# Pool's root for token 5 and the output scales of token 4 ahead of the first scatter issues

## The chip, the cores and the metric

The kernel runs on one core of one Trainium2 chip. The metric is device time in microseconds, the median of several executions. The core has five engines with queues of their own, each of which works in its written order: PE (matrix products), DVE (vector), ACT (scalar), Pool (GpSimd, which also writes the descriptors of indirect DMAs) and SP (issues plain DMAs).

## What is computed

A small vision model over 128 images of 3 x 84 x 84. Patches are embedded, pooled by local attention to four window tokens, and a class token and a class embedding token are added, so that each image has six tokens of 256 numbers. Two attention layers and two feed-forward layers follow; the last one picks one of eight experts per token:

```
h = concat([cls_tok, L0_tok(x)], axis=1)                  # 128 x 6 x 256
h = h + L0_attn(layernorm(h))                             # softmax attention with ALiBi, causal
h = h + L0_ffn(layernorm(h))                              # ternary weights, quantised input
h = h + L1_attn(layernorm(h))                             # gated recurrence over the tokens
h = h + L1_ffn(layernorm(h))                              # expert by floor(x . wr) mod 8

# L1_attn: state = state * exp(logsigmoid(gk) / 16) + v k^T;  out = state q
#          out = layernorm(out) * gamma + beta;  out = (out * silu(x @ Wg)) @ Wout
# L1_ffn:  keys = x . wr + br;  e = floor(keys) mod 8;  y = relu(x @ W1[e] + b1[e]) @ W2[e] + b2[e]
```

## The kernel before

**Layout.** The 128 images lie on the 128 partitions, and the tokens are worked off one after the other (`S` = 6: the class token is 0, the windows are 1 to 4, the class embedding is 5). `h`, the state of every token, is part of the tile `pay`. Its row for a token holds the normalised `h3` (256), `h3` itself (256) and the row's number in the output (1).

**Order.** There is no scheduler. `ORDER` gives for each engine a list of steps `KIND.i`, where `i` is a token, window or patch, and each engine's block calls `step(kind, i)` in that order. Steps of different engines are tied by semaphores only. An engine that waits for one of them holds everything that stands behind in its list.

**The steps around the change**, for a token `t`, by kind:

- First layer. PE's S4 multiplies the attention output by `w_out`; DVE's S4a adds it to `hb` to give `h1` and takes its moments. Pool's **S4a** (L762, L763, L835) makes the root `rs_h` and from it the quantisation scale `rsq`; Pool's **S4b** (L838) adds the feed-forward bias into `hb`. DVE's S4b quantises, PE's S5 and S6 turn and multiply, DVE's S6 (L1558) makes `h2` and its moments (L1320, L1323).
- Second attention. Pool's **S6** (L762, L763, L842) makes the root of `h2` and `nrs`, its negative. PE's S7 turns `h2`, S8a, S8d, S8c and S8b multiply it by `w_gk1`, `w_vg1`, `w_gk2` and `w_qk1`. ACT's S8d (L691, L692, L694), which needs `nrs`, takes the results of S8d, and S8c, S8b, S9a and S9b follow. ACT's S9a (L697) is the gate. DVE's S8 (L1565, L1567) makes the gate's argument, G1 the scores (L1329, L1330).
- Pool's **G3a** (L848) multiplies the values `vd` of all earlier tokens by the gate, the decay. DVE's G3b weighs them (L1371) and folds them (L1378) into `o`; G2a takes the moments of `o`, called `y` here. Pool's **G3b** (L853, L854, L855) forms two products of the token's gate with `gamma` and `beta`, the output scales; Pool's **G2** (L762, L763) is the root of `y`. DVE's G2b (L1599, L1601) makes the final `xh`.
- PE's S10 turns `xh` (L914), ACT's S10 (L675) copies it, PE's S11 multiplies by `w_out1` (L908). DVE's S11a (L1605) adds it to give `h3` with its moments and the key; Pool's **S11** (L762, L763) is the root of `h3`; DVE's S11b (L1612) writes the normalised row.
- PE's **F.n** are `n` products of constants into an unused bank (L1032), each of which shows as two records in the trace. They fill waits.

**Sorting by expert.** When tokens 1 to 3 have their `h3`, DVE computes a slot in DRAM for each of their rows (Q1, Q3). Pool's **Q4.0** and **Q4.1** (L867, three operations each) compare these slots with a row of numbers and give one-hot columns, with which PE gathers the first two expert tiles. Pool's **Q5.0** to **Q5.2** (L872) each issue an indirect DMA that scatters 128 rows to `sorted_rows`. After the lists come the keys of tokens 4 and 5, two more scatters (L886), five for rows that spill over (L890), and twelve expert tiles of 128 rows. SP loads rows for the third tile once all five scatters have landed. The first two tiles take their rows from PE's gather.

`rstd` is the pair of operations that most of Pool's steps consist of, an addition (L762) and, after a wait for it, a power of -0.5 (L763).

Of the kernel before, what the change touches and what calls it, by code (L numbers as in the profile page):

```python
# [49 lines left out]
F = 1024  # L50
# [64 lines left out]
S1b.1 RS.19 CP.23 RA.20 RS.20 CP.24 CP.25 RA.21 CP.26 RS.21 S4b.1 S4a.1 RA.22 CP.27 RA.23 RS.22 CP.28 RS.23 RA.24 CP.29 RS.24 W4.1 S6.1 RA.25 RS.25  # L115
CP.30 G3b.1 S1b.2 S1a.2 RA.26 G2.1 RS.26 RM.2 W0.2 CP.31 W2.2 RA.27 CP.32 RS.27 S11.1 RA.28 RS.28 S4a.2 S4b.2 CP.33 RA.29 RS.29 RA.30 CP.34 CP.35
RA.31 S6.2 RS.30 RS.31 W4.2 S1a.3 E3.0 S1b.3 RA.32 RS.32 G3b.2 RA.33 G2.2 RS.33 RA.34 RA.35 RM.3 W0.3 RS.34 S11.2 RS.35 W2.3 S4a.3 S4b.3 S6.3 G3b.3
G2.3 W4.3 S1a.4 S1b.4 S11.3 S1a.5 S1b.5 S4b.4 S4a.4 S6.4 Q4.0 S4a.5 Q4.1 S4b.5 Q5.0 G3a.4 Q5.1 G3b.4 S6.5 Q5.2 G2.4 G3a.5 G3b.5 S11.4 G2.5 S11.5
""",
    "pe": """  # L120
XT.0 P1.0 CA.0 XT.1 CB.0 XT.2 CA.1 CB.1 XT.3 Z3.0 XT.4 CA.2 HT.0 CB.2 KV.0 S1.0 CA.3 XT.5 S2a.0 CB.3 S2b.0 HT.1 CA.4 XT.6 CB.4 HT.2 KV.1 CA.5 XT.7
# [8 lines left out]
S2b.3 HT.31 CA.34 S10.2 CB.34 KV.31 CA.35 HT.32 CB.35 KV.32 HT.33 S11.2 S3.3 KV.33 HT.34 S4.3 E0.0 W1.3 KV.34 E1.0 HT.35 S5.3 W2.3 S6.3 E1.1 KV.35  # L130
E1.2 S7.3 E1.3 S8a.3 S8d.3 S8c.3 S8b.3 E2.0 E2.1 E2.2 E2.3 W3.3 F.1 W4.3 F.2 W5a.3 F.1 W6.3 F.1 S10.3 W5b.3 S11.3 S1.4 W7.3 S2b.4 S2a.4 F.3 X1.0 F.1
X2.0 F.7 S1.5 F.1 S2b.5 S2a.5 F.8 S3.4 F.1 S4.4 F.33 S5.4 F.7 S6.4 S3.5 Q2.0 F.1 S7.4 S4.5 S8a.4 S8d.4 S8c.4 S8b.4 S5.5 F.3 S6.5 F.16 S7.5 F.1 S8a.5
S8d.5 S8c.5 S8b.5 F.2 S10.4 F.7 S11.4 F.41 S10.5 F.1 S11.5
""",
    "dve": """
BS.0 XH.0 BS.1 XH.1 Z3.0 S1.0 BS.2 XH.2 BS.3 XH.3 BS.4 XH.4 BS.5 S2a.0 S2b.0 A1.0 C1a.0 BS.6 A2.0 C1b.0 Z5.0 A3.0 XH.5 Z4.0 BS.7 XH.6 XH.7 S4a.0 BS.8
# [1651 lines left out]
```

## Time and profile before

| | us |
|---|---|
| median of 3 runs | 443.74 |
| lowest, highest | 443.52, 445.02 |
| the profiled execution | 444.76 |
| its span in the trace | 442.9 |
| PE busy | 424.8 (96%) |
| PE weight loads busy | 334.0 (75%) |
| DVE busy | 279.6 (63%) |
| Pool busy | 197.6 (45%) |
| ACT busy | 153.3 (35%) |

All times in the trace count from the span's start. Busy shares count an engine's instructions, PE's fillers among them. The trace leaves 1.9 us of the profiled execution outside the span.

### The profile page before, as it was taken

The numbers are of one execution on the slowest core, as the hardware profiler recorded it, in microseconds if no ns is written. First come the engines' busy times: TensorE is split into PE (matmuls) and PEld (weight loads), VectorE is DVE, ScalarE is ACT, GpSimd is POOL, SyncE is SP. The second block draws the span as 40 slices with busy tenths as digits, with TensorE's granted clock in tenths as the row PEclk, the third lists the DMA queues.
The fourth block names the chain that finished last, engine by engine and source line by source line (L and its number), as shares of the span: only waits on it lengthen the run. The fifth ranks groups of instructions, "written<-read, shape, count | busy, mean of one in ns | idle before, by whom it ended". The sixth has DMA issues, their size and how long they took to land.

```text
span 442.9 us, 7161 instructions
## 1 busy us (share of the span) xinstructions
PE 424.8 (96%) x2325; PEld 334.0 (75%) x2325; DVE 279.6 (63%) x663; ACT 153.3 (35%) x413; POOL 197.6 (45%) x315
## 2 busy tenths in 40 slices
PE   8999999999999999999999989999879999999994
PEld 7777677667777766766667677796569999999994
DVE  0323853696788949987896998896776723242421
ACT  2344355466445464544644612003130112121211
POOL 2465476258656657464735342216982240101011
PEclk9999999999999999999999998999969999999998
DMA  8999995130000000004100369006100196389990
GB/s 321 379 274 208 178 213 203 33 154 1 1 2 1 0 0 2 1 1 156 63 1 0 97 207 317 0 2 202 49 24 1 50 296 208 121 285 348 362 306 12
DMA packets 36641, 56.28 MB, mean 127 GB/s; under 512 B 5055, under 2 KB 27807, under 8 KB 36608
## 3 DMA queue, kind: packets, MB, share of 16 engines
q1 hardware_dynamic: 33648, 52.39, 38.0%
q0 software_dynamic: 1376, 1.98, 1.3%
q10 hardware_dynamic: 1584, 1.50, 1.1%
q8 instruction: 18, 0.29, 0.3%
q14 instruction: 15, 0.12, 0.1%
HBM read 50.54 MB, written 7.48 MB: 131 GB/s over the span
## 4 chain that ended last, share of the span: by engine, by line
PE 78%; DVE 13%; POOL 5%; issue 3%; ACT 1%; POOLq 0%; DVEq 0%; ACTq 0%
PE pConv L985 16%; PE pKV L908 16%; PE pM L1272 9%; PE pM L908 8%; PE pXm L971 3%; PE pXm L1032 3%; PE pHT L914 3%; PE pXm L1259 2%; PE pHT L1259 2%; PE pXl L1259 2%; PE pConv L1259 2%; PE pXm L945 2%; PE pT L914 2%; DVE prod L1329 1%; DVE att L1330 1%
## 5 line engine op out<-in xcount | busy, mean ns | idle before, releaser
L985 PE MATMUL pConv<-cwT,xTm 128*128 128x256 f32 x288 | 74.1, 380 | 0.8 <-ACT vecT L617 0.7
L908 PE MATMUL pKV<-la_wkv,xhT 128*128 128x512 f32 x144 | 67.8, 593 | 0.0
L985 PEld LDWEIGHTS pConv<-cwT,xTm 128*128 128x128 f32 x288 | 50.6, 190 | 11.1 <-issue 6.0
L787 POOL TENSOR_TENSOR red_sum<-red_sum,pe_sb 128x256 f32<-128x256 f32 x32 | 24.6, 768 | 39.3 <-ACT pe_sb L595 39.3
L896 POOL DMA_INDIRECT out<-kv x12 | 11.7, 972 | 68.2 <-DVE kv L1733 68.2
L908 PEld LDWEIGHTS pKV<-la_wkv,xhT 128*128 128x128 f32 x144 | 26.1, 189 | 19.3 <-issue 18.2
L776 POOL COPY xp<-arena 128x588 f32<-128x588 f32 x36 | 28.1, 781 | 24.7 <-PE pXl L971 18.9
L1032 PEld LDWEIGHTS pXm<-w_qkv,cst 128*128 128x128 f32 x276 | 35.1, 201 | 1.9 <-issue 1.4
L1272 PE MATMUL pM<-arena,kv 128*128 128x256 f32 x160 | 36.2, 379 | 0.0
L1032 PE MATMUL pXm<-w_qkv,cst 128*128 128x128 f32 x276 | 36.2, 285 | 0.0
L601 ACT ACTIVATE xhT<-pHT,vecT 128x128 f32<-128x128 f32 x72 | 29.1, 457 | 17.4 <-PE pHT L914 11.1
L614 ACT COPY kv<-pKV 128x512 f32<-128x512 f32 x36 | 21.1, 585 | 36.4 <-PE pKV L908 36.4
L1272 PEld LDWEIGHTS pM<-arena,kv 128*128 128x128 f32 x160 | 29.6, 190 | 3.6
L1383 DVE BATCH_NORM_STATS2 bnp<-pe_sb 128x6 f32<-128x256 f32 x36 | 15.0, 416 | 27.5 <-ACT pe_sb L595 27.2
L1388 DVE TENSOR_SCALAR pe_sb<-pe_sb,mvp,rsp 128x256 f32<-128x256 f32 x36 | 19.4, 539 | 19.5 <-POOL rsp L763 19.0
L1723 DVE TENSOR_SCALAR kv<-pXm,kv 128x128 f32<-128x128 f32 x24 | 7.3, 346 | 35.8 <-PE pXm L1259 35.8
L586 ACT COPY xTm<-pXm 128x512 f32<-128x512 f32 x36 | 21.2, 589 | 19.9 <-PE pConv L985 12.0
L723 ACT ACTIVATE kv<-pXl,kv 128x128 f32<-128x128 f32 x24 | 7.5, 363 | 56.4 <-PE pXl L1259 56.4
L675 ACT COPY xT<-pT 128x256 f32<-128x256 f32 x24 | 9.0, 374 | 49.3 <-PE pT L921 24.9
L595 ACT COPY pe_sb<-pConv 128x256 f32<-128x256 f32 x36 | 13.5, 374 | 29.5 <-PE pConv L985 29.5
L971 PEld LDWEIGHTS pXm<-cst,xp 128*128 128x128 f32 x144 | 17.8, 141 | 7.5 <-issue 5.3
L763 POOL TENSOR_TENSOR rsp<-rsp,mhalf 128x1 f32<-128x1 f32 x36 | 21.6, 601 | 3.0
(324 smaller groups left out, 907.7 us busy)
## 6 DMA issues: line engine op xcount, KB each, us to landing
arena<-in_L_ffn_W SPq DMA_DIRECT2D x22, 1024.0 KB, 6.8
arena<-in_x SPq DMA_DIRECT2D x6, 1764.0 KB, 9.1
sorted_rows<-kv SPq DMA_DIRECT2D x1, 3078.0 KB, 26.1
kv<-in_L_ffn_b SPq DMA_DIRECT2D x13, 128.0 KB, 4.7
kv<-sorted_rows ACTq DMA_DIRECT2D x10, 128.5 KB, 4.7
kv<-sorted_rows SPq DMA_DIRECT2D x10, 128.0 KB, 5.1
arena<-in_L_ffn_W SPq DMA_DIRECT2D x2, 512.0 KB, 5.2
w_qkv<-in_L_attn_W_qkv SPq DMA_DIRECT2D x1, 768.0 KB, 11.1
```

Of the source, the lines that this page charges most:

```text
L586: a.copy(xTm[:, i % 2, :], pXm[0:P, :]).then_inc(s["xm_ready"], 1)
L601: ins = a.activation(xhT[:, k, :], pHT[:, k * P:(k + 1) * P], ACT.Identity, scale=vecT[:, 4 + k:5 + k], bias=vecT[:, 6 + k:7 + k])
L763: return g.tensor_tensor(dst, dst, mhalf[:, 0:dst.shape[1]], ALU.pow)
L776: g.tensor_copy(xp[:, i % 2, :].rearrange("p (r w) -> p r w", w=PS), strip[:, b, :, col:col + PS]).then_inc(s["xp_ready"], 1)
L787: g.tensor_tensor(red_sum[:, :], red_sum[:, :], src, ALU.add).then_inc(s["red_added"], 1)
L908: ins = pe.matmul(dst, lhs(k), w[:, k, n0:n1], start=(k == 0), stop=(k == KC - 1))
L914: ins = pe.transpose(dst_bank[:, at + k * P:at + (k + 1) * P], src[:, k * P:(k + 1) * P], ident)
L971: ins = pe.transpose(dst, xp[:, i % 2, c * P:c * P + k], ident)
L985: ins = pe.matmul(pConv[:, 0:C], l, cwT[0:k, c, :], start=(c == 0), stop=(c == NCH - 1))
L1032: pe.matmul(pXm[:, 0:P], ident, w_qkv[:, 0, 0:P], start=True, stop=True)
L1259: ins = pe.matmul(hid[pair][:, (c % 2) * P:(c % 2 + 1) * P], w1p[b][k][:, c * P:(c + 1) * P], xsT[b % 2][:, k * P:(k + 1) * P], start=(k = ...
L1272: ins = pe.matmul(yb[b % 2][:, 0:C], hT[:, c, :], w2p[b][c], start=(c == 0), stop=(c == FC - 1))
```

## The change

Only the order of steps in two lists changes. In Pool's list, behind S6.4, the root and bias of token 5 (S4a.5, S4b.5) come ahead of the first columns. The root of its `h2` (S6.5) comes ahead of token 4's output scales (G3b.4). Q4.1 goes behind the root of token 4's `y` (G2.4). The three scatter issues Q5.0, Q5.1 and Q5.2 go to the end, among the last roots. In PE's list a pair of fillers in front of S10.4 is left out, and seven behind it become ten. Every operation is still there, apart from one filler more in all.

```diff
     "pool": """
 ...
-G2.3 W4.3 S1a.4 S1b.4 S11.3 S1a.5 S1b.5 S4b.4 S4a.4 S6.4 Q4.0 S4a.5 Q4.1 S4b.5 Q5.0 G3a.4 Q5.1 G3b.4 S6.5 Q5.2 G2.4 G3a.5 G3b.5 S11.4 G2.5 S11.5
+G2.3 W4.3 S1a.4 S1b.4 S11.3 S1a.5 S1b.5 S4b.4 S4a.4 S6.4 S4a.5 S4b.5 Q4.0 G3a.4 S6.5 G3b.4 G2.4 Q4.1 G3a.5 G3b.5 S11.4 Q5.0 G2.5 Q5.1 S11.5 Q5.2
     "pe": """
 ...
-S8d.5 S8c.5 S8b.5 F.2 S10.4 F.7 S11.4 F.41 S10.5 F.1 S11.5
+S8d.5 S8c.5 S8b.5 S10.4 F.10 S11.4 F.41 S10.5 F.1 S11.5
```

Pool's queue before, from the second root of token 5's first layer (`rsq`) to the root of its `h2` (`nrs`):

```order
264 L835 TENSOR_SCALAR rsq<-rs_h,qscale 128x1
265 L867 TENSOR_SCALAR kv<-kv 128x128 x3
266 L838 TENSOR_TENSOR hb<-pay,bc_f_bias 128x256
267 L872 DMA sorted_rows<-pay,sloti 1536x513
268 L848 TENSOR_TENSOR vd<-vd,xh 128x1024
269 L872 DMA sorted_rows<-pay,sloti 1536x513
270 L853 TENSOR_TENSOR hb<-hb,pay 128x256
271 L854 TENSOR_TENSOR pay<-hb,bc_gamma 128x256
272 L855 TENSOR_TENSOR hb<-hb,bc_beta 128x256
273 L762 TENSOR_SCALAR rs_h<-mv_h 128x1
274 L763 TENSOR_TENSOR rs_h<-rs_h,mhalf 128x1
275 L842 TENSOR_SCALAR nrs<-rs_h 128x1
```

The same place in Pool's queue now:

```order
263 L835 TENSOR_SCALAR rsq<-rs_h,qscale 128x1
264 L838 TENSOR_TENSOR hb<-pay,bc_f_bias 128x256
265 L867 TENSOR_SCALAR kv<-kv 128x128 x3
266 L848 TENSOR_TENSOR vd<-vd,xh 128x1024
267 L762 TENSOR_SCALAR rs_h<-mv_h 128x1
268 L763 TENSOR_TENSOR rs_h<-rs_h,mhalf 128x1
269 L842 TENSOR_SCALAR nrs<-rs_h 128x1
270 L853 TENSOR_TENSOR hb<-hb,pay 128x256
271 L854 TENSOR_TENSOR pay<-hb,bc_gamma 128x256
272 L855 TENSOR_TENSOR hb<-hb,bc_beta 128x256
```

The root of `h2` stands directly behind the decay (L848), and neither an issue (L872) nor the scales are in front of it.

Pool's queue now, from the root of token 4's `y` to its end; `rs_h` at 280 is the root of token 4's `h3`, at 286 that of token 5's:

```order
273 L762 TENSOR_SCALAR rs_y<-mv_y 128x1
274 L763 TENSOR_TENSOR rs_y<-rs_y,mhalf 128x1
275 L867 TENSOR_SCALAR kv<-kv 128x128 x3
276 L848 TENSOR_TENSOR vd<-vd,xh 128x1280
...
281 L763 TENSOR_TENSOR rs_h<-rs_h,mhalf 128x1
282 L872 DMA sorted_rows<-pay,sloti 1536x513
283 L762 TENSOR_SCALAR rs_y<-mv_y 128x1
284 L763 TENSOR_TENSOR rs_y<-rs_y,mhalf 128x1
285 L872 DMA sorted_rows<-pay,sloti 1536x513
286 L762 TENSOR_SCALAR rs_h<-mv_h 128x1
287 L763 TENSOR_TENSOR rs_h<-rs_h,mhalf 128x1
288 L872 DMA sorted_rows<-pay,sloti 1536x513
```

The second columns stand in front of the decay for token 5, and an issue each in front of the last two roots, where none of them stood before.

PE's queue around the last two outputs:

```order
 L908 MATMUL pM<-w_qk,xT 128x512 x2
-L1032 MATMUL pXm<-w_qkv,cst 128x128 x2
-L914 MATMUL pT<-cst,xh 128x128 x2
-L1032 MATMUL pXm<-w_qkv,cst 128x128 x7
+L914 MATMUL pT<-cst,xh 128x128 x2
+L1032 MATMUL pXm<-w_qkv,cst 128x128 x10
 L908 MATMUL pM<-w_out,xT 128x256 x2
```

The turn of token 4's output follows token 5's products directly, with ten fillers behind it.

## Rows read from the trace of the kernel before

**Rows 1.** Chain that ended last: start us, length us, what.
```profile
321.56 1.07 POOL sorted_rows L872
...
323.70 0.50 DVE xh L1601
...
324.94 2.99 PE pXm L1032 x14
327.92 1.71 PE pM L908 x4
329.63 9.42 PE pXm L1032 x82
```

**Rows 2.** Waits, 285 to 443 us, PE: us in total, times, longest.
```profile
PE pT L914 <- DVE xh L1601: 4.2, 1, 4.2
```

**Rows 3.** Timeline of Pool: start us, us, instruction [idle before].
```profile
303.54 2.17 POOL L867 TENSOR_SCALAR kv<-kv 128x128 f32<-128x128 f32 x3
...
310.30 2.28 POOL L872 DMA_INDIRECT sorted_rows<-pay,sloti  x1 [0.18 <-issue]
312.60 2.37 POOL L848 TENSOR_TENSOR vd<-vd,xh 128x1024 f32<-128x1024 f32 x1
315.15 2.29 POOL L872 DMA_INDIRECT sorted_rows<-pay,sloti  x1 [0.18 <-issue]
317.47 0.74 POOL L853 TENSOR_TENSOR hb<-hb,pay 128x256 f32<-128x256 f32 x1
...
319.80 0.23 POOL L762 TENSOR_SCALAR rs_h<-mv_h 128x1 f32<-128x1 f32 x1
...
325.05 3.89 POOL L848 TENSOR_TENSOR vd<-vd,xh 128x1280 f32<-128x1280 f32 x1 [1.45 <-ACT xh L697]
...
331.48 1.94 POOL L763 TENSOR_TENSOR rs_h<-rs_h,mhalf 128x1 f32<-128x1 f32 x1
...
348.21 1.09 POOL L886 DMA_INDIRECT sorted_rows<-pay,sloti  x1 [5.17 <-DVE sloti L1678]
```

**Rows 4.** Timeline of DVE, 305 to 340 us.
```profile
309.61 1.85 DVE L1329 TENSOR_TENSOR prod<-k,q 128x1280 f32<-128x1280 f32 x1
...
315.08 1.49 DVE L1371 TENSOR_TENSOR prod<-vd,att 128x1280 f32<-128x1280 f32 x1 [0.89 <-POOL vd L848]
...
319.47 0.18 DVE L1323 BATCH_NORM_AGGREGATE mv_y<-bn_y 128x2 f32<-128x6 f32 x1
321.15 0.48 DVE L1565 SCALAR_TENSOR_TENSOR xh<-pT,rs_h,bc_bgk 128x256 f32<-128x256 f32 x1 [1.50 <-POOL nrs L842]
...
324.44 1.75 DVE L1329 TENSOR_TENSOR prod<-k,q 128x1536 f32<-128x1536 f32 x1
...
329.74 0.42 DVE L1605 TENSOR_TENSOR pay<-pM,pay 128x256 f32<-128x256 f32 x1 [1.75 <-PE pM L908]
...
331.25 1.75 DVE L1371 TENSOR_TENSOR prod<-vd,att 128x1536 f32<-128x1536 f32 x1
...
337.98 0.48 DVE L1601 SCALAR_TENSOR_TENSOR xh<-xh,rs_y,hb 128x256 f32<-128x256 f32 x1 [0.53 <-POOL rs_y L763]
```

**Rows 5.** Timeline of ACT: the gate of token 4, and the first operation of token 5.
```profile
310.30 0.40 ACT L697 ACTIVATE xh<-xh 128x256 f32<-128x256 f32 x1
...
321.07 0.47 ACT L691 ACTIVATE pay<-pM,nrs 128x256 f32<-128x256 f32 x1 [5.62 <-POOL nrs L842]
```

**Rows 6.** Timeline of PE: S8d.5, and the output product of token 5.
```profile
315.08 1.98 PE L908 MATMUL pM<-w_vg,xT 128*128 128x512 f32 x4
...
339.73 1.13 PE L908 MATMUL pM<-w_out,xT 128*128 128x256 f32 x4 [0.24 <-ACT xT L675]
```

**Rows 7.** Stretches: length, busy PE PEld DVE ACT POOL, PEclk, DMA, GB/s.
```profile
262.00:265.00 3.00, 1.39 (x7) 1.15 (x8) 2.75 (x8) 0.37 (x1) 0.96 (x3) 1.00 0.89 282
265.00:269.00 4.00, 3.97 (x15) 2.90 (x15) 1.94 (x6) 1.18 (x3) 2.25 (x5) 0.57 1.07 361
323.00:330.00 7.00, 5.75 (x23) 5.40 (x24) 4.51 (x5) 2.33 (x7) 5.44 (x4) 0.52 0.10 38
```

## Prediction

> **What bounds the kernel now.** The page's busy shares put PE at 96%, which misleads here, because PE also runs products of constants whose results nobody reads (kind `F`). So the view to start from is the chain that ended last. From 302 to 324 us it is Pool, then one operation of DVE, and then PE to the end [rows 1]. Among Pool's pieces is a scatter issue at 321.56, and behind it stood the root for token 4's output, so that DVE's last operation of token 4's `y` could only start at 323.70. The table of waits says what this cost PE: 4.2 us [rows 2]. Pool's own timeline shows why it is late: its order puts two scatter issues of 2.28 and 2.29 us, two groups of one-hot columns and the decay ahead of the root of token 5's `h2` at 319.80 [rows 3], for which ACT had waited 5.62 us [rows 5]. The reader is to see there that Pool has no idle time between 303.5 and 319.8: it is a full queue in a bad order, not a late input.
>
> Behind this stretch twelve expert tiles run back to back on PE. DVE works on the slots before that, and both start from token 5's output. So the question is how much earlier token 5's `y` is turned on PE. In the profile that happens when PE's 41 fillers end, 329.63 + 9.42 = 339.05 us [rows 1], with DVE's part done 0.6 us before (337.98 + 0.48) [rows 4].
>
> **Part 1: S4a.5 and S4b.5 ahead of the first columns.** They stood between and behind groups of one-hot columns; such a group is three operations and 2.17 us [rows 3]. They now follow token 4's root directly and end by about 307. DVE comes to the result only behind its own S8.4, so I count no gain there. One side effect: `hb` (L838) no longer runs just ahead of the first issue, beside the start of DVE's product L1329, which took 1.85 us for 1280 elements where a product of the same shape took 1.49 at 315.08 [rows 4]. I put 0.36 us to this, a gain on DVE.
>
> **Part 2: the decay G3a.4 without an issue in front.** It waits for ACT's gate, ready at 310.30 + 0.40 = 310.7 [rows 5]. Pool is free by about 309.2 (307 and one group of columns). It was at 312.60 behind the issue [rows 3]. It starts at 310.75, and its 2.37 us end at about 313.5, allowing for the end of DVE's product at 311.1. DVE's row at 315.08 had waited 0.89 [rows 4], so DVE itself was free at 314.19, now 0.36 earlier: its product starts at about 313.8. That is 1.3 us earlier, and the wait for Pool is gone.
>
> **Part 3: S6.5, the root of `h2`, ahead of the gains.** This is the largest term. It began at 319.80 [rows 3], and ACT went on at 321.07 [rows 5]: 1.2 us, of which two operations, all that the roots of `y` and `h3` have, are 0.9. Its input is ready at 313.8, but DVE's product starts at the same moment and reads two operands from SBUF. Two rows show what Pool does then: a root (L763) took 1.94 us at 331.48 under DVE's product of 331.25 to 333.00 [rows 3, 4], and the decay took 3.89 us at 325.05, with its first 1.1 us under the product of 324.44, against 2.37 x 1280/1024 = 2.96. So Pool stands while that product runs. The root is then done at 313.8 + 1.49 + 1.2 = 316.5 rather than 321.0. The next in line is PE's own product, which ends at 315.08 + 1.98 = 317.06 [rows 6]. So ACT starts on token 5 at 317.1, not 321.07. The Trainium skill (SBUF — State Buffer, Who interferes with whom) states this as an exclusive lock for the whole instruction, whoever is first. By that rule the root could also go first and be done at 315.1; since 317.06 follows anyway the sum is the same here, though not in the rival on the lock below.
>
> **Part 4: token 4's output.** DVE's product at 313.8 is followed by fold and moments; from 315.08 to 319.47 + 0.18 they were 4.57 us, so now to 318.4. Then come S8.5 (it began at 321.15 [rows 4], a wait for Pool that is gone) and the first half of G2b.4, by their three rows' length of 0.4 to 0.5 each some 1.3 us, to 319.7. Pool meanwhile does the gains (317.47 to 319.80 in the profile [rows 3], 2.3 us; now from 316.5, to 318.8) and the root of `y` (0.9), done at 319.7 with no issue in front. The final operation starts at 319.8 to 320.4; I take 320.1 against 323.70 [rows 1], 3.6 us earlier. PE turns `xh` at 320.65 after idling some 1.05 us (its products of token 5, the last of which follow the row of [rows 6] and don't move, end at 319.6) instead of 4.2 [rows 2].
>
> **Part 5: the clock.** In the profile the granted clock has a mean of 0.52 from 323 to 330 us [rows 7], that is 6.7 us at the level of 1.2 GHz, behind a wait of 4.2 us. There 14 fillers took 2.99 us and the output's four matmul records 1.71 us [rows 1], against 14 x 9.42/82 = 1.61 and 1.13 us [rows 6] at full clock. With a wait of 1.05 us I expect no fall. The nearest row is not far off, though: a stretch with 1.39 us of PE busy in 3.00 was followed by 4 us with a mean of 0.57, 3.4 us of them at the lower level [rows 7]. Expected: turn at 320.65, ten fillers (20 rows, 2.3 us) up to 323.3, output 1.13 us, ended at 324.4 rather than 329.63. The three more fillers cost nothing that matters, since DVE comes for the output only at 324.65 (part 6).
>
> **Part 6: DVE's chain to token 5's `y`.** The scores of token 5 were at 324.44; `k` from ACT now allows 321.1. To `pay` at 329.74 it took 5.30, of which 1.75 was a wait for PE [rows 4]: 3.55 are left, 324.65. Then 1.51 to the product (331.25), then 6.73 to the last operation (337.98, in it 0.53 of waiting for Pool's root), then 0.48. Without new waits `y` is ready at 321.1 + 3.55 + 1.51 + 6.73 + 0.48 = 333.4. PE's fillers end at 324.4 + 9.4 = 333.8.
>
> **Part 7: what Pool now owes.** The work that was pulled aside has to be done somewhere. From 319.7 Pool has the second columns (2.2 us, of which one part stands under DVE's 1.75 us product), then the decay (2.8 to 2.96): done at about 326.8, where DVE wants it at 326.15. That is a new wait of 0.65, between 0 and 1.3. DVE's product of 1.75 us comes next, and under it Pool stands; then gains 2.3 and token 4's `h3` root 0.9, ready at 331.7 against DVE at 331.45: 0.3. Then the first scatter issue stands ahead of the root for token 5's `y`. An issue took 2.28, 2.29 and 1.07 us [rows 1, 3], the long ones beside DVE's products. This one lies under moments, so I take 1.07 plus 0.2: Pool is free at 333.0, where the root is wanted at 332.75: 0.25. The issue could cost 0 to 1.5. Sum 1.2 us: `y` at 334.6, the turn at 334.65. The second issue lies in Pool's idle time before token 5's `h3` moments; the third is over by about 341.5, and Pool was idle for 5.17 us before the fourth [rows 3], which now comes at about 343.9, so later scatters don't move. All that follows moves as a block.
>
> **The sum.** 339.05 to 334.65 is 4.4 us, or 4.3 after the last PE record's overlap. The bounds are 5.2 (only the fillers hold, 333.8) and 2.5 (decay 1.3, root 0.3 and issue 1.5 all at their upper values, 336.5), where rival (a) takes over; the forecast's own range stops at 3.4. The profiled execution took 444.76 us, 1.0 over the median of 443.74 and near the slowest run, 445.02. If the other runs lose less to the low clock than this one, the block gains less against them: 440.5 by the profile, 439.4 by the median; I take 439.9. A measurement tells a change from none at 0.3%, 1.3 us.
>
> **Rivals.** (a) **Pool is only late at another place.** If Pool's gains take the shared access ahead of DVE's last product, up to 0.7 us each, and the first issue runs under DVE's work at 2.28, `y` comes at 336 to 337: gain 2 to 3, 441 to 442.3. For it: the decay that is now tight. Against: in the profile Pool's small operations stood under DVE's product, not the other way. (b) **The clock falls later.** PE waits about 0.9 us before the last turned `y`, then 0.24 for ACT. If the clock falls there for 3.4 us as in [rows 7], PE loses 1.7 us with the slot work behind it: 441.6. (c) **No change**: `y` of token 5 isn't what sets the end, or the profiled wait is absent in the timed runs. Against: PE's 4.2 us wait has no other cause; 443.7. (d) **Slower**: rival (a) grows until PE waits over 2 us before the last turned `y`, and the clock then stays low as from 323 to 330 us. Half of 6.7 us is 3.4 lost in slot work and first tile, against 2.4 gained: +1.0, 444.7. It is decided by PE's wait ahead of the last turned `y`: 4.2 us was enough for it before, the 1 us that I expect is far from that.
>
> **How the numbers follow.** Forecast 0.70 (438.3 to 441.3); (a) 0.13; (b) 0.07; (c) 0.07; (d) 0.03. Range 438.3 to 442.0, which leaves out (c), (d) and the upper ends of (a). Faster by over 0.3% (under 442.4): 0.88; within 0.3%: 0.08; slower: 0.04.
>
> **What would show it.** Right: ACT's `pay` L691 of token 5 at 317.1; PE's wait near 320 about 1 us, clock 1.00 from 319 to 334; DVE's last L1601 near 334; a gap of under 1.5 us before the last turned `y`. Wrong: a low clock after 320 or 334; Pool's decay L848 (1280) ending after 327.5; an issue of over 2 us between `rs_h` and `rs_y` near 332; unequal distance from the last output product to the end.

## The result and the profile after

The changed kernel took 440.29 us (median of 6 runs, 439.30 to 440.89), the kernel before in the same comparison 444.10 us (6 runs, 443.52 to 445.02). The ratio is 0.9908 with a 95% interval of 0.989 to 0.9926, which is 4.1 us less (the two medians alone lie 3.8 us apart). The forecast was 439.9 us. Gains below go by the ratio too, unless spans are named. The profiled execution took 440.39 us with a span of 438.6, where that of before had 442.9.

Pool's timeline after (start us, length us, instruction, and in brackets the idle time before it), the place of [rows 3]:

```profile
310.98 2.50 POOL L848 TENSOR_TENSOR vd<-vd,xh 128x1024 f32<-128x1024 f32 x1 [1.78 <-ACT xh L697]
314.08 1.38 POOL L762 TENSOR_SCALAR rs_h<-mv_h 128x1 f32<-128x1 f32 x1 [0.60 <-DVE mv_h L1323]
315.55 0.57 POOL L763 TENSOR_TENSOR rs_h<-rs_h,mhalf 128x1 f32<-128x1 f32 x1
...
319.83 3.56 POOL L867 TENSOR_SCALAR kv<-kv 128x128 f32<-128x128 f32 x3
323.36 2.89 POOL L848 TENSOR_TENSOR vd<-vd,xh 128x1280 f32<-128x1280 f32 x1
326.21 0.82 POOL L853 TENSOR_TENSOR hb<-hb,pay 128x256 f32<-128x256 f32 x1
327.11 2.12 POOL L854 TENSOR_TENSOR pay<-hb,bc_gamma 128x256 f32<-128x256 f32 x1
...
331.29 1.24 POOL L872 DMA_INDIRECT sorted_rows<-pay,sloti  x1 [0.40 <-issue]
332.63 0.23 POOL L762 TENSOR_SCALAR rs_y<-mv_y 128x1 f32<-128x1 f32 x1
```

The root of token 5's `h2` now begins at 314.08 instead of 319.80, and Pool waits for others (1.78 and 0.60 us) where it had been full. Its first operation takes 1.38 us, up to 315.46, with DVE's product beside it up to 315.38. The second columns pay for their new place: 3.56 us instead of 2.25, with DVE's score product beside them.

DVE and PE after, the same columns, the places of [rows 4] and [rows 1, 2, 6]:

```profile
313.91 1.47 DVE L1371 TENSOR_TENSOR prod<-vd,att 128x1280 f32<-128x1280 f32 x1
...
319.83 0.48 DVE L1601 SCALAR_TENSOR_TENSOR xh<-xh,rs_y,hb 128x256 f32<-128x256 f32 x1
...
321.05 1.76 DVE L1329 TENSOR_TENSOR prod<-k,q 128x1536 f32<-128x1536 f32 x1 [0.30 <-ACT k L683]
...
324.63 0.42 DVE L1605 TENSOR_TENSOR pay<-pM,pay 128x256 f32<-128x256 f32 x1
...
325.65 0.89 DVE L1608 CUSTOM_DVE_ANT_0 o<-pay,bc_wr 128x256 f32<-128x256 f32 x1
...
326.47 2.18 DVE L1371 TENSOR_TENSOR prod<-vd,att 128x1536 f32<-128x1536 f32 x1
...
333.65 0.48 DVE L1601 SCALAR_TENSOR_TENSOR xh<-xh,rs_y,hb 128x256 f32<-128x256 f32 x1 [0.54 <-POOL rs_y L763]
```

```profile
320.37 0.44 PE L914 MATMUL pT<-cst,xh 128*128 128x128 f32 x2 [0.71 <-DVE xh L1601]
320.64 2.40 PE L1032 MATMUL pXm<-w_qkv,cst 128*128 128x128 f32 x20
322.87 1.03 PE L908 MATMUL pM<-w_out,xT 128*128 128x256 f32 x4
323.74 9.32 PE L1032 MATMUL pXm<-w_qkv,cst 128*128 128x128 f32 x82
334.19 0.44 PE L914 MATMUL pT<-cst,xh 128*128 128x128 f32 x2 [1.13 <-DVE xh L1601]
...
335.09 1.13 PE L908 MATMUL pM<-w_out,xT 128*128 128x256 f32 x4 [0.24 <-ACT xT L675]
```

The same two turns in the trace of before, and DVE's L1608 there:

```profile
324.25 0.69 PE L914 MATMUL pT<-cst,xh 128*128 128x128 f32 x2 [4.19 <-DVE xh L1601]
...
338.88 0.38 PE L914 MATMUL pT<-cst,xh 128*128 128x128 f32 x2
```

```profile
330.75 0.56 DVE L1608 CUSTOM_DVE_ANT_0 o<-pay,bc_wr 128x256 f32<-128x256 f32 x1
```

PE's wait ahead of token 4's turned `y` is 0.71 us instead of 4.19, the four matmuls behind the fillers take 1.03 us, and the wait of 1.75 us in front of DVE's `pay` at 324.63 is gone. The last `y` is turned at 334.19 instead of 338.88, 4.7 us earlier; 0.4 of that is lost again on the way to the end (442.9 - 338.88 = 104.0 before, 438.6 - 334.19 = 104.4 after).

The stretches of the profile after: length, busy PE, PEld, DVE, ACT, POOL, then the granted clock, DMA share and GB/s.

```profile
319.00:323.00 4.00, 3.29 (x25) 2.64 (x24) 3.52 (x6) 3.03 (x8) 3.88 (x4) 1.00 0.00 0
323.00:330.00 7.00, 7.00 (x62) 6.90 (x61) 6.86 (x8) 0.00 (x0) 6.85 (x5) 1.00 0.01 2
330.00:334.00 4.00, 3.06 (x28) 2.87 (x26) 3.29 (x6) 0.00 (x0) 3.12 (x6) 1.00 0.17 66
```

The clock stays at its upper level (2.4 GHz) from 319 to 334 us, through both waits, where the mean from 323 to 330 had been 0.52 [rows 7].

**How to read the times below.** The changed kernel was timed again twice, each time beside other kernels:

> The changed kernel once more, on the chip of the three kernels beside it. 0.991 of the time before, 440 us; the turn of token 5's y within 0.3 us of 334.2. If the gain were a matter of the chip, the ratio would leave 0.989 to 0.993.

> The changed kernel, as the measure on this chip for the three beside it: 440 us, ratio 0.991. Its executions should fall into two groups 0.9 to 1 us apart, by a mean clock of 0.996 and more or of 0.994 and less (a stretch at half clock near 266 us, far ahead of the changed part).

Measured: 439.64 us, ratio 0.9904 (0.9887 to 0.992), and 440.58 us, ratio 0.9922 (0.9908 to 0.9937). So the gain is not one of a chip. The 17 executions of the changed kernel do fall into two groups: 439.3 to 439.85 us where the mean clock was 0.996 or more (8 of them), 440.2 to 441.27 at 0.995 or less (9). What separates them in the three profiles is a stretch far ahead of the change: from 262 to 270 us the granted clock is 0.79 in the profiled execution of the result and 1.00 in that of either repetition, and DVE's score product of token 4 starts at 309.77 there and at 308.88 and 308.78 in the repetitions. The fourteen other executions have no profile, so for them only the mean clock speaks. So the kernel's median depends on how its few executions fall, by up to 1 us, and profiles are compared below with those of the same early clock: spans of 442.9 (before) and 438.6 with the low stretch, and 437.6 or 437.7 (the changed kernel) without.

### The profile page after: what moved, and what is told of

Its sections match the earlier page's. It is cut to its first block, busy times and chain, and to the rows that moved or that the text cites. A ratio compares the mean times of both kernels' runs of the same rounds, so it can differ in the third digit from the quotient of the medians.

```text
span 438.6 us, 7165 instructions
## 1 busy us (share of the span) xinstructions
PE 422.3 (96%) x2327; PEld 331.4 (76%) x2327; DVE 280.8 (64%) x663; ACT 153.5 (35%) x413; POOL 197.4 (45%) x315
## 4 chain that ended last, share of the span: by engine, by line
PE 72%; DVE 17%; DMA 4%; issue 2%; SPq 2%; ACT 1%; POOL 1%; DVEq 0%; POOLq 0%; ACTq 0%
PE pKV L908 16%; PE pConv L985 15%; PE pM L1272 9%; PE pM L908 8%; DMA kv<-in_L_ffn_ternary_weight 4%; PE pXm L971 3%; PE pHT L914 3%; PE pXm L1259 2%; PE pXl L1259 2%; PE pHT L1259 2%; PE pConv L1259 2%; DVE prod L1329 2%; DVE att L1330 2%; DVE o L1378 2%; PE pT L921 2%
## 5 line engine op out<-in xcount | busy, mean ns | idle before, releaser
L1032 PE MATMUL pXm<-w_qkv,cst 128*128 128x128 f32 x278 | 34.5, 276 | 0.0
L1032 PEld LDWEIGHTS pXm<-w_qkv,cst 128*128 128x128 f32 x278 | 33.4, 193 | 1.4 <-issue 1.0
```

The costliest lines, as they stand in the source:

```text
L1032: pe.matmul(pXm[:, 0:P], ident, w_qkv[:, 0, 0:P], start=True, stop=True)
```

## Experiments

**The issues alone.** Before with its three issues at their new places; columns, roots, scales and fillers as before:

```diff
-Q4.0 S4a.5 Q4.1 S4b.5 Q5.0 G3a.4 Q5.1 G3b.4 S6.5 Q5.2 G2.4 G3a.5 G3b.5 S11.4 G2.5 S11.5
+Q4.0 S4a.5 Q4.1 S4b.5 G3a.4 G3b.4 S6.5 G2.4 G3a.5 G3b.5 S11.4 Q5.0 G2.5 Q5.1 S11.5 Q5.2
```

> The kernel before with one part of the change alone: the three scatter issues go to their new places at the end (one ahead of token 5's y root, one ahead of its last root, one behind). Columns, scales and roots keep their old order, and PE keeps its old fillers. Theory A (the issues are what made Pool late; the order of roots and scales is secondary): Pool loses 5.6 us of issues from its full stretch, token 5's h2 root is ready at about 318.9, token 4's last y operation starts at 320.5, and token 5's y is ready at 334.2, since no second group of columns runs against the decay: 440.2, ratio 0.991. Rival B (the order of the roots is what counts, as my part 3 has it as the largest term): ACT's start on token 5 is worth most, and with the root behind the scales the gain is 2 us or less, 442.2.

Measured: 440.69 us, ratio 0.9924 (0.9904 to 0.9945): 3.4 us. The profiled execution has the low early stretch and a span of 439.4, 3.5 under that of before and 0.8 over that of the changed kernel. On Pool and DVE:

```profile
309.78 0.74 POOL L838 TENSOR_TENSOR hb<-pay,bc_f_bias 128x256 f32<-128x256 f32 x1
311.17 2.91 POOL L848 TENSOR_TENSOR vd<-vd,xh 128x1024 f32<-128x1024 f32 x1 [0.65 <-ACT xh L697]
```

```profile
310.01 1.86 DVE L1329 TENSOR_TENSOR prod<-k,q 128x1280 f32<-128x1280 f32 x1
...
314.51 1.61 DVE L1371 TENSOR_TENSOR prod<-vd,att 128x1280 f32<-128x1280 f32 x1
...
320.48 0.48 DVE L1601 SCALAR_TENSOR_TENSOR xh<-xh,rs_y,hb 128x256 f32<-128x256 f32 x1
...
334.39 0.55 DVE L1601 SCALAR_TENSOR_TENSOR xh<-xh,rs_y,hb 128x256 f32<-128x256 f32 x1 [0.54 <-POOL rs_y L763]
```

Token 4's product comes 0.6 us later than with the whole change, and 0.7 remain at the last `y`. Some 0.2 of that was there already when DVE began token 4's gate (L1565 at 307.13, against 306.93 with the whole change). Theory A holds: the issues are at least four fifths of the gain.

**The root ahead of the scales alone.** Before with one exchange:

```diff
-Q5.1 G3b.4 S6.5 Q5.2 G2.4
+Q5.1 S6.5 G3b.4 Q5.2 G2.4
```

> The kernel before with one exchange alone: token 5's h2 root (S6.5) ahead of token 4's scales (G3b.4), issues where they were. Theory A: ACT starts at 318.8 instead of 321.1, but the root of token 4's y still stands behind the third issue, its last operation comes at 323.5 instead of 323.7, and token 5's scores come behind that: gain 0.2 us, 443.9. Rival B (ACT's start decides): gain 2 us, 442.1.

Measured: 444.42 us beside 444.32, ratio 1.0005 (0.9993 to 1.0017). No gain. The trace shows why:

```profile
320.60 1.30 POOL L872 DMA_INDIRECT sorted_rows<-pay,sloti  x1 [0.17 <-issue]
321.98 0.24 POOL L762 TENSOR_SCALAR rs_y<-mv_y 128x1 f32<-128x1 f32 x1
```

```profile
322.97 0.48 DVE L1601 SCALAR_TENSOR_TENSOR xh<-xh,rs_y,hb 128x256 f32<-128x256 f32 x1 [2.02 <-POOL rs_y L763]
```

DVE's last operation of token 4 now waits 2.02 us for the root of `y`, which still stands behind the third issue; it had waited 1.22 us before. The root of `h2` came earlier, and the next root took its place. (This profile lacks the early low stretch, so its waits can be set beside those of before, but its start times can't.)

**The scales ahead of the root, in the changed kernel.** The exchange taken back:

```diff
-G3a.4 S6.5 G3b.4 G2.4
+G3a.4 G3b.4 S6.5 G2.4
```

> The changed kernel with token 4's scales (three operations, 2.2 us) back ahead of token 5's h2 root; everything else as changed. Theory A: the root comes at 318.5 instead of 316.5, ACT starts at 318.5 instead of 317.2, but DVE's own fold and moments end at 318.4 to 318.7 anyway, so that token 5's scores start only 0.4 us later: 440.6, 0.1% slower than the changed kernel. Rival B: the 1.3 us by which ACT starts later all come out at the end, 441.5.

Measured: 439.6 us, ratio 0.9898 (0.9881 to 0.9915), beside 0.9904 for the changed kernel on the same chip; the span is 437.7 in both profiles, both without the early low stretch. The start of ACT did move, from 316.32 in that profile of the changed kernel to 316.96:

```profile
316.96 0.47 ACT L691 ACTIVATE pay<-pM,nrs 128x256 f32<-128x256 f32 x1 [2.52 <-POOL nrs L842]
```

```profile
317.45 0.47 DVE L1565 SCALAR_TENSOR_TENSOR xh<-pT,rs_h,bc_bgk 128x256 f32<-128x256 f32 x1
```

ACT waits for Pool again, but DVE comes to the gate of token 5 (L1565) only when its moments are done, at 317.45, and does not wait. No worth of the exchange can be measured in either surrounding.

**The first columns ahead of token 5's root, in the changed kernel.**

```diff
-S4a.5 S4b.5 Q4.0 G3a.4
+Q4.0 S4a.5 S4b.5 G3a.4
```

> The changed kernel with the first columns (2.2 us) back ahead of token 5's first-layer root and bias: it takes back the first exchange alone. Pool was idle for 1.30 us before that root and for 1.78 before the decay in the trace of the changed kernel, so the columns should fit ahead of the root and the decay still start at 311.0: no change, 440.2 (theory A). Rival: the root comes 1.1 us later and token 5's quantisation, ffn product and h2 with it: 0.5 to 1 us slower, 441.

Measured: 440.21 us, ratio 0.9918 (0.9903 to 0.9933), beside 0.9922 for the changed kernel on that chip. No change that the times can show, as theory A has it: in that profile the decay starts behind 3.23 us of idle time, all of it for ACT's gate.

```profile
310.43 2.51 POOL L848 TENSOR_TENSOR vd<-vd,xh 128x1024 f32<-128x1024 f32 x1 [3.23 <-ACT xh L697]
```

The trace does show a small price. This profile lacks the early low stretch, and its span is 438.0 against 437.6 and 437.7; the bias (L838) now runs from 306.48, and DVE's L1567 beside it took 0.80 us instead of 0.42.

So neither of the two exchanges of a root has a share in the gain that the times can show. What is left beside the issues, 0.7 to 0.8 us, was found by subtraction; no run moves it alone. The rows of the run with the issues alone say where part of it lies. Pool still waited 0.65 us for ACT ahead of the decay, so the second columns did not make the decay late there. But they had pushed the bias to 309.78, and DVE's score product took 1.86 us behind it, where it takes 1.49 in the changed kernel.

**An issue in the gap ahead of the decay.** The changed kernel with one issue moved:

```diff
-Q4.0 G3a.4 S6.5 G3b.4 G2.4 Q4.1 G3a.5 G3b.5 S11.4 Q5.0 G2.5
+Q4.0 Q5.0 G3a.4 S6.5 G3b.4 G2.4 Q4.1 G3a.5 G3b.5 S11.4 G2.5
```

> The changed kernel with the first scatter issue put into Pool's idle 1.78 us ahead of the decay (at 309.3), instead of ahead of the root of token 5's y. By length it fits (an issue took 0.97 to 1.24 us where DVE ran no product of two SBUF operands). Theory A (Pool and DVE lock each other out): DVE's score product starts at 309.8, so either the issue takes over 2 us and the decay starts at 311.5 or later, or the product starts later; token 4's product comes 0.3 to 0.8 us later and the time is 440.6. Rival (an idle gap is free): 440.0, or 0.1 better.

Measured: 439.91 us, ratio 0.991 (0.9895 to 0.9924), beside 0.9922 for the changed kernel. The two theories lie 0.6 us apart, which is within this interval; what decides is the trace. The rival is right and my theory wrong for this case:

```profile
309.13 1.24 POOL L872 DMA_INDIRECT sorted_rows<-pay,sloti  x1 [0.19 <-issue]
310.73 2.50 POOL L848 TENSOR_TENSOR vd<-vd,xh 128x1024 f32<-128x1024 f32 x1 [0.36 <-ACT xh L697]
```

```profile
309.52 1.49 DVE L1329 TENSOR_TENSOR prod<-k,q 128x1280 f32<-128x1280 f32 x1
```

The issue began 0.4 us ahead of DVE's product and took 1.24 us, and the product kept its 1.49 us too. In [rows 3, 4] the issue of 310.30 began inside DVE's product of 309.61 and took 2.28. So in the row above, the only one of its kind, an issue that was already running was not held, nor did it hold the product. The issues that began under a product, two in [rows 3] and one at 315.73 in the run with the filled wait below, ended 0.9 to 1.1 us behind the product's end.

**Another tail.** The changed kernel with three moves at once: the second columns go behind the root of token 5's `y`, the root of token 4's `h3` (S11.4) goes ahead of token 5's scales (G3b.5), and the second issue goes behind the last root:

```diff
-G2.4 Q4.1 G3a.5 G3b.5 S11.4 Q5.0 G2.5 Q5.1 S11.5 Q5.2
+G2.4 G3a.5 S11.4 G3b.5 Q5.0 G2.5 Q4.1 S11.5 Q5.1 Q5.2
```

> The changed kernel with Pool's tail in another order: second columns behind the root of token 5's y, token 4's h3 root ahead of token 5's scales, second issue behind the last root. In the trace of the changed kernel the columns took 3.56 us because DVE's score product held them, the decay ended at 326.25 and DVE's key product and weighing took 0.89 and 2.18 us where they had 0.56 and 1.75. If that is Pool and DVE holding each other up, the decay ends at 325.6, both of DVE's products are back at their old length, token 5's y is ready 0.8 us earlier and the time is 439.5. If these lengths have another cause, there is no gain (440.3). If the columns are now too late for PE's gather, 1 us is lost (441.3).

> The kernel with the second columns behind the root of token 5's y once more, beside the changed kernel on one chip. In runs of the same early clock it should be 0.7 us under the changed kernel (437.0 against 437.7 us of span in the first pair): ratio to the kernel before 0.989, 439.4 us.

Measured: 439.35 us, ratio 0.9896 (0.9879 to 0.9913), and 439.49 us, ratio 0.9893 (0.9878 to 0.9907), against 0.9904 and 0.9922 of the changed kernel beside them. Split by mean clock, its 9 executions took 438.68 to 438.93 us at 0.996 and more (3) and 439.32 to 439.92 below (6), where the changed kernel's groups begin at 439.3 and 440.2: in neither group do the two kernels overlap. Spans: 437.0 against 437.7 without the early low stretch, 437.5 against 438.6 with it. From the second of the two, which has that stretch as the profile of the result does:

```profile
325.56 0.39 DVE L1608 CUSTOM_DVE_ANT_0 o<-pay,bc_wr 128x256 f32<-128x256 f32 x1
325.88 1.75 DVE L1371 TENSOR_TENSOR prod<-vd,att 128x1536 f32<-128x1536 f32 x1
...
332.65 0.49 DVE L1601 SCALAR_TENSOR_TENSOR xh<-xh,rs_y,hb 128x256 f32<-128x256 f32 x1 [0.54 <-POOL rs_y L763]
```

```profile
321.31 4.18 POOL L848 TENSOR_TENSOR vd<-vd,xh 128x1280 f32<-128x1280 f32 x1 [1.67 <-ACT xh L697]
325.74 0.30 POOL L762 TENSOR_SCALAR rs_h<-mv_h 128x1 f32<-128x1 f32 x1 [0.25 <-DVE mv_h L1323]
326.12 1.94 POOL L763 TENSOR_TENSOR rs_h<-rs_h,mhalf 128x1 f32<-128x1 f32 x1
```

DVE's two operations are back from 0.89 and 2.18 us to 0.39 and 1.75, and the last `y` comes 1.0 us earlier (332.65 against 333.65). Now it is Pool's small root that stands under DVE's product (1.94 us), where nobody waits for it. This version beats both kernels, by 0.7 to 1.1 us over the changed one in like executions.

Which of the three moves does it was not tested, and the rows don't speak for the columns alone. In the run with the issues alone no columns stand ahead of this decay either, and the decay ended at 326.31; but the scales followed it directly, and L1608 took 0.80 us and the product 2.27. So the exchange of S11.4 with G3b.5, which keeps the scales out of DVE's way, has a part in it at the least.

**The clock.** Before, Pool unchanged, with PE kept busy through its wait:

```diff
-S8b.5 F.2 S10.4 F.7 S11.4 F.41
+S8b.5 F.18 S10.4 F.7 S11.4 F.41
```

> The kernel before, Pool unchanged, with 18 fillers instead of 2 in front of the turn of token 4's y: PE is kept busy through the wait of 4.2 us. Theory A says that the wait costs twice, once as a late y and once by the low clock behind it: the clock then stays at 1.00 from 319 to 334, the seven fillers take 1.6 us, the output 1.1, DVE's wait of 1.75 us for it goes away, and token 5's y is turned at about 336.8 instead of 339.05: gain 2.1 us, 442.0. Rival C (the low clock costs nothing since DVE's chain sets the end): 444.1. Rival D (the fillers themselves are in the way): 0.3 us slower.

Measured: 443.96 us beside 444.32, ratio 0.9984 (0.9973 to 0.9994), 12 runs. A gain, but 0.7 us instead of 2.1.

```profile
328.58 0.42 DVE L1605 TENSOR_TENSOR pay<-pM,pay 128x256 f32<-128x256 f32 x1
329.60 0.80 DVE L1608 CUSTOM_DVE_ANT_0 o<-pay,bc_wr 128x256 f32<-128x256 f32 x1
330.33 2.27 DVE L1371 TENSOR_TENSOR prod<-vd,att 128x1536 f32<-128x1536 f32 x1
```

```profile
309.76 1.97 POOL L838 TENSOR_TENSOR hb<-pay,bc_f_bias 128x256 f32<-128x256 f32 x1
```

The clock stayed up and DVE's wait for PE of 1.75 us is gone, as expected. PE still waited 1.25 us there, and the granted clock was 1.00 from 319 to 334. But without its wait DVE meets Pool's scales: 0.80 and 2.27 us instead of 0.56 and 1.75, 0.8 us given back. In this execution another 0.6 us went ahead of it all: Pool's `hb` took 1.97 us under DVE's product, where in the profile of before `hb` had come first and DVE had waited. Whether that was so in the other eleven executions can't be seen. The 1.75 us are not paid in every execution either. In the profile of the run with the root first, where PE's list is that of before, PE waited 4.15 us at the same place, the mean clock from 323 to 330 us was 0.76 instead of 0.52, and DVE waited half as long for PE:

```profile
328.14 0.42 DVE L1605 TENSOR_TENSOR pay<-pM,pay 128x256 f32<-128x256 f32 x1 [0.89 <-PE pM L908]
```

So about 0.7 of the change's 4.1 us (0.3 to 1.2 by the interval) could have been had by the clock alone.

**Fillers.** The changed kernel with PE's old fillers, and with half of the 41:

```diff
-S10.4 F.10 S11.4 F.41
+F.2 S10.4 F.7 S11.4 F.41
```

> The changed kernel with PE's old fillers: 2 ahead of token 4's turned y and 7 behind, instead of 0 and 10. The two take 0.46 us of a wait of 0.7; the output of token 4 comes 0.7 us earlier, but DVE comes for it only at 324.63, and the 41 fillers end 0.7 us earlier, so that PE waits 1.8 us before the last turned y rather than 1.1. Theory A: no change within 0.2 us, 440.3. Rival: that longer wait lets the clock fall, and PE's work behind it costs 1 to 1.7 us more, 441.5.

```diff
-S10.4 F.10 S11.4 F.41
+S10.4 F.10 S11.4 F.20
```

> The changed kernel with 20 instead of 41 fillers ahead of the last turned y: PE idles from about 328.3 to 334.2. Theory A: the clock falls to 0.50 near 331 to 332 and stays there past 337; the turn takes 0.2 us longer, token 5's output product 0.9 and the gathers behind it up to 1.5: 442 to 443. Rival (fillers do nothing, DVE's chain alone sets the end): 440.3.

Measured: 440.36 us, ratio 0.9898 (0.9882 to 0.9914), for the old fillers, with a span of 438.5: no change. And 442.0 us, ratio 0.9938 (0.9919 to 0.9957), for 20: 1.6 us over the old fillers beside it by the medians, and 1.9 over the changed kernel by the spans of the profiles with the low early stretch (440.5 against 438.6), with `y` ready at the same time.

```profile
334.24 0.69 PE L914 MATMUL pT<-cst,xh 128*128 128x128 f32 x2 [6.04 <-DVE xh L1601]
...
335.39 2.08 PE L908 MATMUL pM<-w_out,xT 128*128 128x256 f32 x4
337.26 2.61 PE L1224 MATMUL pT<-kv,pay 128*128 128x128 f32 x12
```

After 6.04 us of waiting the output product took 2.08 us instead of 1.13. The mean clock from 334 to 340 us was 0.54. A wait of 1.43 us there (old fillers) brought no such thing.

## Why the prediction was right, and where its steps were not

The forecast of 439.9 us and its range hold, and so does the chain of reasons: Pool's full queue set token 4's `y`, the end moved with the last turned `y`, and the slots and tiles behind it moved nearly as a block. That the sum's 4.3 us is also what the spans show (442.9 to 438.6) is partly luck: the last turn came 0.5 us earlier than forecast (334.19 for 334.65), and the block behind it lost 0.4. Point by point:

- **Part 1.** Pool's times came as reckoned (end of S4b.5 at 306.98 for 307), and DVE's score product of token 4 took 1.49 us instead of 1.85. The exchange of the root with the first columns itself has no effect that the times can show, by the run with the columns first; the 0.36 us belong to `hb` being out of the way.
- **Part 2.** Decay at 310.98 for 310.75, DVE's product at 313.91 for 313.8.
- **Part 3.** ACT's start at 317.22 for 317.1, with the root held by DVE's product, as the sum had it. But I called this "the largest term", and no worth of the exchange with the scales (the gains, in the prediction) can be measured: by the run with the scales first DVE needs the root only after its own fold and moments, and by the run with the root first alone the next root, behind an issue, takes its place. The issues' going alone made the root early enough: in the run with the issues alone ACT started at 318.74, and DVE did not wait for the root either. What the step found was real time on ACT, but it was not on the path. The step that failed is the ranking: I compared the new start with PE's product only, not with DVE's.
- **Part 4.** Last operation of token 4 at 319.83 for 320.1, the turn at 320.37 for 320.65.
- **Part 5.** The clock stayed up, and PE's rows came as reckoned: ten fillers in 2.40 us for 2.3, the output in 1.03 for 1.13. What was too high is the 2.1 us that I expected later for the clock alone: the run with the filled wait gives 0.7, as DVE meets Pool as soon as PE is early.
- **Part 6.** DVE's chain: `pay` at 324.63 for 324.65.
- **Part 7.** New waits of 0.8 us where I had 1.2 (321.05 + 3.55 + 1.51 + 6.73 = 332.84 to the start of the last operation, measured 333.65). The decay was through at 326.25, not 326.8. The wait lay elsewhere: DVE's two operations were held by Pool, 0.33 and 0.43 us over [rows 4] and the 0.56 us that L1608 took before. The prediction had said of this direction, under rival (a), that the profile showed only Pool standing under DVE, although its own part 1 had read 0.36 us of the other direction out of [rows 4]. The root of `h3` and the first issue, put at 0.3 and 0.25 us, cost nothing: the issue took 1.24 us, and Pool's root of `y` began 0.1 us behind DVE's moments (332.53), as it had before.
- **The block.** It lost 0.4 us, which I had at nothing. The step that failed is the one that let the third issue cost nothing behind the last root. It runs beside DVE's slot work, and a small operation of DVE, L1642, lasts until the issue is over (339.80 and 339.82):

```profile
338.63 1.19 POOL L872 DMA_INDIRECT sorted_rows<-pay,sloti  x1 [0.23 <-issue]
```

```profile
339.35 0.45 DVE L1642 CAST keyi<-keys 128x2 int32<-128x2 f32 x1
...
345.64 0.43 DVE L1690 TENSOR_SCALAR cnti<-cnti 128x8 int32<-128x8 int32 x1
```

L1642 had taken 0.17 us before; it took 0.43 to 0.45 in every run with an issue at this place. With the other tail, where the issue begins earlier, it kept its 0.17, and the next cast (L1643) took 0.25, up to 0.04 us ahead of that issue's end. The 0.43 us at L1690 end with the second L886 issue (346.07) and are hardly new: before, its neighbour L1691 took 0.36 instead of 0.17 beside the same issue. So 0.28 of the 0.4 us are the third issue's, 0.07 the other's, and 0.05 had been lost before them.
- **Rivals.** (a) happened in part: Pool's scales held DVE's last product for 0.43 us, where (a) had up to 0.7 for each of the three, and the first issue was not held. (b) and (d) did not happen; the run with 20 fillers gives the price of a low clock at that place, 1.6 to 1.9 us, where I had 1.7 in (b) and 3.4 in (d). (c) did not happen either: three comparisons show the gain.

## What to carry to other kernels

When an in-order engine is full and others wait for it, move out first what nobody waits for, here the scatter issues: they were at least four fifths of the gain, while the two exchanges of token 5's roots, which others do wait for, changed nothing that could be measured. Before a step is called the largest, look at everything its consumer needs, not at the first input that is late. And work moved aside still meets someone: look for a place where no product of two SBUF operands runs on DVE; here the other tail was worth another 0.7 to 1.1 us.

## What the runs showed of the hardware

- In these traces Pool and DVE hold each other up in both directions, and the one that starts first decides. Under DVE's product a root operation of 0.57 us took 1.94, columns of 2.2 us took 3.56, and `hb` of 0.72 us took 1.97. Behind Pool's L848 and L853, DVE's L1608 took 0.89 us instead of 0.39 and the product 2.18 instead of 1.75. The Trainium skill (SBUF — State Buffer, Who interferes with whom) states an exclusive lock on a shared port pair, and these rows agree.
- An issue that began 0.4 us ahead of the product took 1.24 us and left it at 1.49; one that began under it took 2.28. The same section of the Trainium skill says that a DVE instruction with two SBUF inputs contends with a GpSimd instruction that reads SBUF, not with one that only writes it. The two rows would fit an issue that reads at its start and writes afterwards; no run here tests that.
- An issue that was running did hold small operations of DVE: the cast L1642 (128x2) took 0.45 us instead of 0.17 and ended 0.02 us ahead of the issue's end. Two small operations earlier under the same issue (338.89 and 339.08) were not held. That too would fit an issue that does something else in its last part than in its first; it was not tested.
- PE's clock kept its upper level (2.4 GHz) over waits of 0.71, 1.13 and 1.43 us in this stretch, and was at the lower one (1.2 GHz) behind waits of 4.19 and 6.04 us. Some 50 us earlier the same program ran a stretch partly at the lower level in one profile (mean 0.79 from 262 to 270 us) and not in two others, and the spans differ by 0.9 to 1 us: more than some of the differences measured here.
